# Softmax attention: two float16 parts, operands stacked by DMA from transposed q and k, 64-row score pairs, values in half blocks

### What is the reference?

```python
EMBED, H, KV = 512, 32, 8
D = EMBED // H          # 16
REP = H // KV           # 4
xq = (x @ wq + bq).reshape(B, S, H, D)
xk = (x @ wk + bk).reshape(B, S, KV, D)
xv = (x @ wv + bv).reshape(B, S, KV, D)
q = _rope(xq, cos, sin)
k = _rope(xk, cos, sin)
k = jnp.repeat(k, REP, axis=2)
v = jnp.repeat(xv, REP, axis=2)
scores = jnp.einsum('bqhd,bkhd->bhqk', q, k) / jnp.sqrt(jnp.float32(D))
probs = jax.nn.softmax(scores.astype(jnp.float32), axis=-1)
out = jnp.einsum('bhqk,bkhd->bqhd', probs, v).reshape(B, S, E)
...
x = x + _L1_attn_ref(_layernorm(x, axis=-1), ...)   # B = 2, S = 1024
```

### What does the change do?

q and k are scaled by a bound worked out from the largest weight, transposed once by TensorE in the projection (five transposes for each tile of rows), and kept as a high and a low float16 part. The stacks are three products, 48 rows, and are put together in both partition halves by DMA alone: 12 DMAs for a unit's queries, 6 for each half of a key head, 8 for the maxima. Both passes issue their matmuls as pairs on rows 0 to 63 and 64 to 127. The second pass has three psum banks, and the block of values goes in two halves of 256 columns between the score pairs. The transposes of the maxima and of the result borrow a slot of the first pass.

```diff
-NSPLIT = 6
-KS = NSPLIT * HD
+NPROD = 3
+KS = NPROD * HD
 HALF = P // 2
+QF = QK * HD // P
 VW = 32
+
+S_TOP, S_ONE, ROPE_GROWS = 2.0 ** 13, 2.0 ** 15, 1.5
...
+        QKT = psum[:, 6:8, :].rearrange("p a n -> p (a n)")[:, 0:QF * P]
+
         def qkv_pe(pe):
             phase = "att"
+            pe.wait_ge(sem("att_top"), 1)
+            pe.matmul(bank[7][:, 0:2], ones[:, :], w_top[:, :], start=True, stop=True).then_inc(sem("att_bound"), 1)
             transpose_pe(pe, phase, 0, 0, True, PRJ_XT[0])
             pe.wait_ge(sem("att_lo"), KC)
+
+            def turn(t, s):
+
+                pe.wait_ge(sem("att_qk"), t + 1)
+                if not fixed_below(t, 1):
+                    pe.wait_ge(sem("qk_lo"), t)
+                for f in range(QF):
+                    mm = pe.transpose(QKT[:, f * P:(f + 1) * P],
+                                      qk[:, s, 8 * f:8 * f + 8, :].rearrange("p h d -> p (h d)"), ident[:, :])
+                mm.then_inc(sem("qk_turned"), 1)
...
                 product_pe(pe, PRJ_Q[s][:, :], s, wq_hi, wq_lo, 0, 512)
+                if not first:
+                    turn(t - 2, s)
                 product_pe(pe, PRJ_KV[s][:, 0:256], s, wq_hi, wq_lo, 512, 768).then_inc(sem("used"), 1)
             tiles(pe, None, 0, tile)
+            turn(NT - 2, 0)
+            turn(NT - 1, 1)
...
+            def turned(t):
+
+                act.wait_ge(sem("qk_turned"), t + 1)
+                if fixed_below(t, 1):
+                    act.wait_ge(sem("att_scale"), 1)
+                act.activation(qkt_hi[:, :, t, :], QKT.rearrange("p (f n) -> p f n", f=QF), ACT.Copy,
+                               scale=s_up[:, 0:1]).then_inc(sem("qk_hi"), 1)
...
+        def weight_top_dve(dve, chain):
+
+            dve.wait_ge(sem("att_loaded"), ATT_LOADED)
+            chain(dve.tensor_reduce(w_top[:, :], stage[:, WQKV[0]:WQKV[1]].rearrange("p (a n) -> p a n", a=2), AX,
+                                    ALU.max, apply_absolute_value=True))
+            chain(dve.tensor_tensor(w_top[:, :], w_top[:, :], w_top[:, :], ALU.mult))
+            chain(dve.tensor_reduce(b_top[:, :], bqkv[:, 0:QK * HD], AX, ALU.max, apply_absolute_value=True))
+            dve.sem_inc(sem("att_top"), 1)
...
+            def low(t):
+
+                dve.wait_ge(sem("qk_hi"), t + 1)
+                dve.scalar_tensor_tensor(qkt_lo[:, :, t, :], QKT.rearrange("p (f n) -> p f n", f=QF), s_up[:, 0:1],
+                                         qkt_hi[:, :, t, :], ALU.mult, ALU.subtract).then_inc(sem("qk_lo"), 1)
...
-        ST = [bank[4], bank[5]]
-        PV = bank[6]
-        TR = bank[7]
-        TRB = TR[:, :].bitcast(BF16)
+        ST = [bank[4], bank[5], bank[6]]
+        PV = bank[7]
         SPAN = 2 * TB * 2
         UNITS = 4 * KV
-        TURNS = 5
         PAIR = 2
+        AHEAD = 12
+        PARTS = 2
+        Q_COPIES, K_COPIES, ROW_COPIES = 16 * 12, 16 * 6, 16 * 8
+        Q_HI, Q_LO = (0, 2 * HD, HALF, HALF + 2 * HD), (HD, HALF + HD)
+        K_HI, K_LO = (0, HD, HALF, HALF + HD), (2 * HD, HALF + 2 * HD)
...
+                if i == 0:
+                    pe.wait_ge(sem("k_in"), K_COPIES * (2 * kv + d // 2 + 1))
+                    pe.wait_ge(sem(f"q_in{d % 2}"), Q_COPIES * (2 * kv + d // 2 + 1))
+                if i < 2:
+                    if not fixed_below(u, 1):
+                        pe.wait_ge(sem("max_read"), 16 * u + (i - 1))
+                elif i == 2:
+                    pe.wait_ge(sem("max_read"), 16 * u + 2)
+                elif i == 3:
+                    if not fixed_below(u, 3):
+                        pe.wait_ge(sem("out_read"), u - 2)
+                    elif u > 0:
+                        pe.wait_ge(sem("nmt_ready"), u)
+                    else:
+                        pe.wait_ge(sem("max_read"), 2)
+                else:
                     pe.wait_ge(sem("max_read"), 16 * u + (i - 1))
-                pe.matmul(SB[t % 2][:, 0, :], qst[0:HALF, d % 4, j, t * P:(t + 1) * P],
-                          kst[0:HALF, d // 2 % 2, 0:512], start=True, stop=True)
-                pe.matmul(SB[t % 2][:, 1, :], qup[HALF:P, d % 2, j, t * P:(t + 1) * P],
-                          kup[HALF:P, d // 2 % 2, :], start=True, stop=True).then_inc(sem("score2"), 1)
-
-            def maxima(kv, d):
+                S = SB[slot_of(d, i)]
+                for hf in range(2):
+                    r0 = HALF * hf
+                    pe.matmul(S[:, hf, :], qst[r0:r0 + KS, d % 4, j, t * P:(t + 1) * P],
+                              kst[r0:r0 + KS, d // 2 % 2, hf * 512:(hf + 1) * 512], start=True, stop=True)\
+                      .then_inc(sem("score2"), 1)
...
+            def turns(kv, d):
+
                 u = 4 * kv + d
-                if not exists(u, UNITS):
+                if not exists(u, UNITS + 3):
                     return
-                pe.wait_ge(sem("nm_ready"), u + 1)
-                if fixed_below(u, 2):
-                    pe.wait_ge(sem("stack_sb"), stacks_done(kv, d + 1, 0))
+                if fixed_below(u, UNITS):
+                    pe.wait_ge(sem("max_read"), 16 * u + 1)
+                elif type(u) is not int:
+                    pe.wait_ge(sem("max_read"), 16 * u + 1)
                 else:
-                    pe.wait_ge(sem("out_read"), u - 1)
-                apart(pe, sem("apart_pe"))
-                pe.transpose(TRB[0:2 * PAIR * TB, 0:P], nm[:, :, :].rearrange("p a c -> p (a c)"), identb[:, :])\
-                  .then_inc(sem("nm_ps"), 1)
-
-            def values(kv, st):
+                    pe.wait_ge(sem("max_read"), 16 * UNITS)
+                    pe.wait_ge(sem("out_read"), u - 3)
+                S = SB[d % 2]
+                if exists(u - 1, UNITS):
+                    pe.wait_ge(sem("nm_ready"), u)
+                    apart(pe, sem("apart_pe"))
+                    pe.transpose(S[:, 0, :].bitcast(F16)[0:2 * PAIR * TB, 0:P], nm[:, :, :].rearrange("p a c -> p (a c)"),
+                                 identh[:, :]).then_inc(sem("nm_ps"), 1)
+                if exists(u - 3, UNITS):
+                    pe.wait_ge(sem("pv_sb"), u - 2)
+                    for i in range(4):
+                        mm = pe.transpose(S[:, 1, i * P:(i + 1) * P], pvs[:, i * P:(i + 1) * P], ident[:, :])
+                    mm.then_inc(sem("out_turned"), 1)
...
+                parts = PARTS if kt else 1
+                if part >= parts:
+                    return
+                n = 512 // parts
+                last = part == parts - 1
                 for i in range(4):
-                    mm = pe.matmul(PV[32 * i:32 * i + 32, :], vst[:, d // 2 % 2, kt, :], pp[:, 4 * (st % 2) + i, :],
-                                   start=(kt == 0), stop=(kt == TB - 1), tile_position=(0, 32 * i))
-                mm.then_inc(sem("pv_step"), 1)
-
-            def turn_out(kv, d):
-                u = 4 * kv + d
-                if not exists(u, UNITS):
+                    mm = pe.matmul(PV[32 * i:32 * i + 32, part * n:(part + 1) * n], vst[:, d // 2 % 2, kt, :],
+                                   pp[:, 4 * (st % 2) + i, part * n:(part + 1) * n],
+                                   start=(kt == 0), stop=(kt == TB - 1 and last), tile_position=(0, 32 * i))
+                if last:
+                    mm.then_inc(sem("pv_step"), 1)
...
+            def scores(kv, st, j):
+
+                g, d, kt = SPAN * kv + st, st // TB, st % TB
+                if not exists(g, SPAN * KV):
                     return
-
-                if exists(u + 3, UNITS):
-                    pe.wait_ge(sem("stack_sb"), stacks_done(kv, d + 3, 0))
-                elif u == UNITS - 3:
-                    pe.wait_ge(sem("stack_sb"), TURNS * 2 * KV)
-                elif u == UNITS - 2:
-                    pe.wait_ge(sem("nmt_ready"), UNITS)
-                else:
-                    pe.wait_ge(sem("out_read"), UNITS - 1)
-                pe.wait_ge(sem("pv_sb"), u + 1)
-                for i in range(4):
-                    mm = pe.transpose(TR[:, i * P:(i + 1) * P], pvs[:, i * P:(i + 1) * P], ident[:, :])
-                mm.then_inc(sem("out_turned"), 1)
+                q = 4 * st + 2 * j
+                if kt == 0 and j == 0:
+                    pe.wait_ge(sem("rows_in"), ROW_COPIES * (4 * kv + d + 1))
+                if q > 0:
+                    pe.wait_ge(sem("probs"), 4 * SPAN * kv + (q - 1))
+                elif not fixed_below(kv, 1):
+                    pe.wait_ge(sem("probs"), 4 * SPAN * kv)
+                for hf in range(2):
+                    r0 = HALF * hf
+                    pe.matmul(ST[(q + hf) % 3][:, :], kst[r0:r0 + KS + 2, d // 2 % 2, kt * P:(kt + 1) * P],
+                              qst[r0:r0 + KS + 2, d % 4, j, hf * 512:(hf + 1) * 512], start=True, stop=True)\
+                      .then_inc(sem("score1"), 1)
 
             def step(kv, st):
-                if (e := at_step(st, -15, 16)) is not None:
-                    keys(kv, e)
```

(168 more changed lines are left out.)

231 lines of the change are left out of this document (85 added, 146 removed).

### Where does the old version spend its time?

How to read it: one execution, slowest core, us unless ns; L and a number is a source line. 1 busy time by engine, 2 the same in 40 slices (tenths; PEclk the granted TensorE clock), 3 DMA queues, 4 the chain that set the end, 5 groups by cost and what they waited for, 6 DMA issues and landing times.

```text
span 3669.1 us, 69427 instructions
## 1 busy us (share of the span) xinstructions
PE 3416.0 (93%) x22236; PEld 2226.9 (61%) x22236; DVE 2156.3 (59%) x3414; ACT 1529.9 (42%) x2674; POOL 1142.8 (31%) x1269
## 2 busy tenths in 40 slices
PE   6799999999999999999999999687769999999976
PEld 5577777777777777777777777465642222222224
DVE  4555554554554555555555555646777777777746
ACT  2322323323323233233233232134328877877864
POOL 2243333333333233233243332223442222222204
PEclk9899999999999999999999999889879999999988
DMA  1200000000000000000000000100000000000001
GB/s 70 77 17 17 28 18 17 30 16 17 30 16 21 26 16 29 19 16 29 19 16 29 19 16 29 48 34 1 0 9 12 13 12 12 12 13 12 12 4 47
DMA packets 33678, 80.16 MB, mean 22 GB/s; under 512 B 6032, under 2 KB 11856, under 8 KB 29104
## 3 DMA queue, kind: packets, MB, share of 16 engines
q1 hardware_dynamic: 33008, 77.00, 6.5%
q10 hardware_dynamic: 576, 2.10, 0.1%
HBM read 60.99 MB, written 8.39 MB: 19 GB/s over the span
## 4 chain that ended last, share of the span: by engine, by line
PE 81%; ACT 7%; issue 5%; DVE 3%; POOL 2%; DMA 1%; ACTq 1%; DVEq 0%; SPq 0%; POOLq 0%
PE psum L647 18%; PE psum L632 18%; PE psum L708 10%; PE psum L402 6%; PE psum L1548 5%; PE psum L1509 5%; ACT pp L1588 4%; PE psum L694 3%; PE psum L728 3%; PE psum L689 3%; PE psum L730 3%; PE psum L1480 2%; PE psum L678 1%; PE psum L378 1%; PE psum L1466 1%
## 5 line engine op out<-in xcount | busy, mean ns | idle before, releaser
L1630 DVE TENSOR_REDUCE m<-psum 128x1 f32<-128x1024 f32 x512 | 602.5, 1220 | 199.2 <-PE psum L1482 199.2
L1588 ACT ACTIVATE pp<-psum 128x512 f32<-128x512 f32 x1024 | 557.3, 597 | 146.8 <-PE psum L1548 130.8
L796 ACT ACTIVATE kvt<-psum,w_down 128x512 f32<-128x512 f32 x256 | 176.2, 688 | 1000.2 <-PE psum L647 1000.2
L913 DVE TENSOR_TENSOR x<-psum,x 128x512 f32<-128x512 f32 x512 | 346.0, 689 | 177.3 <-PE psum L708 170.3
L924 DVE SCALAR_TENSOR_TENSOR y<-gate,at 128x512 f32<-128x512 f32 x128 | 142.9, 1116 | 520.2 <-ACT at L814 520.2
L1548 PE MATMUL psum<-qst,kst 98*128 98x512 bf16 x1024 | 355.2, 389 | 36.5 <-ACT pp L1588 19.6
L959 POOL TENSOR_TENSOR w_lo<-w_raw,w_hi 128x512 f16<-128x512 f32 x131 | 153.0, 1179 | 648.7 <-ACT w_hi L764 638.3
L1548 PEld LDWEIGHTS psum<-qst,kst 98*128 98x128 bf16 x1024 | 88.5, 96 | 412.2 <-ACT pp L1588 399.8
L647 PE MATMUL psum<-w_lo,xa_hi 128*128 128x256 f16 x2048 | 310.0, 274 | 0.0
L647 PE MATMUL psum<-w_hi,xa_lo 128*128 128x256 f16 x2048 | 307.3, 273 | 0.0
L647 PE MATMUL psum<-w_hi,xa_hi 128*128 128x256 f16 x2048 | 307.2, 273 | 0.0
(11 more groups left out here) (251 smaller groups left out, 6118.3 us busy)
## 6 DMA issues: line engine op xcount, KB each, us to landing
w_raw<-in_w_heads SPq DMA_DIRECT2D x33, 1024.0 KB, 4.7
ow_raw<-in_ow_heads SPq DMA_DIRECT2D x32, 256.0 KB, 2.6
qup<-qst SPq DMA_DIRECT2D x64, 128.0 KB, 2.2
x<-in_x SPq DMA_DIRECT2D x4, 1024.0 KB, 14.1
dt_tab<-in_decay SPq DMA_DIRECT2D x32, 128.0 KB, 2.0
x_kept<-x SPq DMA_DIRECT2D x1, 4096.0 KB, 16.1
x_in<-x_kept SPq DMA_DIRECT2D x4, 1024.0 KB, 9.1
out_x<-x SPq DMA_DIRECT2D x2, 2048.0 KB, 7.3
```

The source lines that it names most:

```text
L796: act.activation(kvt[:, r, 2 * half:2 * half + 2, :, :], PKV[half].rearrange("p (c a n) -> p c a n", c=2, a=2), ACT.Silu, scale=w_down[:, ...
L913: dve.tensor_tensor(x[:, tt, :], OUTP[c % 2][:, :], x[:, tt, :], ALU.add)\
L1588: act.activation(pp[:, 4 * (st % 2) + i, :], ST[i % 2][:, :], ACT.Exp, scale=0.25)\
L1630: dve.tensor_reduce(m1[:, i // TB, i % TB:i % TB + 1], SB[i % 2].rearrange("p h n -> p (h n)"), AX, ALU.max).then_inc(sem("max_read"), 1)
```

### What were the times without the change?

| | |
|---|---|
| median time | 3673.49 us |
| fastest of the runs | 3669.93 us |
| the profiled execution's own time | 3670.96 us |
| its span | 3669.1 us |
| busy over the whole span, PE / DVE / ACT / POOL | 93% / 59% / 42% / 31% |
| attention after its projection, first kst memset to last second-pass block | 2694.7 to 3551.1 us |
| mean granted clock of PE | 0.969 |

### Did it help?

Change in run time: -2.3%.

| | before | after |
|---|---|---|
| median time | 3671.71 us | 3587.56 us |
| ratio (95% interval) | | 0.9772 (0.9752 to 0.9791) |
| span of the profiled execution | 3669.1 us | 3587.1 us |

What follows compares the result with a forecast made beforehand. VectorE's maxima were to bound attention's step at 2.65 to 2.7 us. From 3673 us, minus 128 (attention) and 12 (start), plus 14 (projection), 8 (weight bound, last tiles) and 6 (DMA waits), gave 3561; predicted 3560 us, range 3515 to 3615.

Steps and rivals of the forecast that it cites:

- the mechanism in its first half: Attention: engines wait for in-order TensorE, VectorE 128.9 and ScalarE 94.4 of 530 us; the change shortens TensorE's queue.
- The engine named as the next limit: Attention after the change: VectorE, whose two maxima take 2.35 us a step, was to bound the step.
- two allowances of 8 and 6 us: Added costs: 8 us for weight bound, its small operations and last tiles; 6 us for waits on sync-engine DMA issues.
- TensorE's own step: Attention: TensorE's work per step was put at about 2.2 us before the change and 1.8 us after.
- no engine is the limit by itself: Attention before: a 3.18 us step against VectorE's 2.35 and ScalarE's about 2.2 plus 0.3 us; the rest waits for TensorE.
- The step of attention: Attention: 3.18 us falls to 2.65 to 2.7 us, VectorE's 2.35 plus some 0.3 us; 256 steps save 128 us.
- The projection: Projection: five transposes, a ScalarE and a VectorE pass per tile add 0.9 us for each of 16 tiles, 14 us.
- The start: Start of attention: the first unit's stacks can be copied during the projection, about 12 us less.
- The bound on the weights: Weight bound, its chain of small operations and the projection's last tiles: some 8 us more together.
- The DMA waits: Sync engine's DMA issues for keys and maxima come close to their deadlines: 6 us allowed for waits.
- The way to the other side: Attention: shorter matmuls lower TensorE's clock, 1.8 us work becomes 3.6, kernel about 3790 us; slower by over 2%: chance 0.05.

### Why was the prediction right, and where it was not?

**The main cause.** The kernel is 84 us faster because in attention ScalarE and VectorE wait much less for TensorE's scores. Before, ScalarE was busy 649.37 us of attention's 814; after, 664.38 us of 711. So its time without work fell by 118 us while its work grew by 15. TensorE had made it wait: two score blocks in a row spanned 0.61 us and a block of values 1.07 us, in one queue. Three things in the change shorten what lies between two exponentials, and with each left out alone the changed kernel (3587.56 us) got slower: with two psum banks for the pairs in place of three it took 3827.95 us, with the two blocks of the second pass in a row 3665.41 us, with whole blocks of values 3640.57 us. In the first and the last TensorE's work stays as it is, but for fewer weight loads in the last, so it counts when the work is done and not only how much it is. The pairing is the piece without which little is left: without it attention takes 785.3 us, so that 28 of its 102 us remain, and the kernel is 0.2% faster than before. It also shortens TensorE's work, and without it PE was busy 97% of attention (95% before the change), so how much of its 78 us is less work and how much is less waiting stays open. The three prices, 371 us together, are no shares of attention's gain of 102 us: the two-bank kernel refills its banks pair by pair, and the kernel before did it block by block. What the dropped stack copies of ScalarE and stack transposes of TensorE gave (41.8 and 25.8 us busy in 530 us of attention before) was not measured alone.

**The time.** 3560 us was forecast with 3515 to 3615 us, and 3588 us came. The direction was right, and so was the mechanism in its first half: the waits for TensorE shrank. The engine named as the next limit was not the one. The distance of 28 us is smaller than the misses in it: attention fell short by 26 us, the projection cost 10 more and the start gave 3 less, while two allowances of 8 and 6 us came to 2.9 us. That the allowances covered 11 us of the misses is luck.

**TensorE's own step, taken as 2.2 us before and 1.8 us after.** The prediction gave two second-pass blocks at 0.61 us and a block of values at 1.07 us as the source. Twice the one and once the other are 2.29 us, and the two first-pass tiles of a step, 0.39 us each, are not in that sum. PE was busy 773.72 / 256 = 3.02 us a step before and 627.52 / 256 = 2.45 us after. Both hold waits inside overlapping matmuls, so TensorE's need lies below them: two blocks in a row of the kernel before, for one, spanned 0.88 us where the second waited for an exponential. But no run shows the 2.2 and 1.8 us, and "no engine is the limit by itself" put TensorE too far from its limit: with the pairing left out it was busy 2.97 us of a step of 3.07 us.

**The step of attention, forecast 2.65 to 2.7 us, measured 2.78 us.** This term was mis-sized: 128 us forecast, 102 measured. The prediction took ScalarE's four exponentials at the old 2.2 us and named VectorE's maxima as the next limit. The diff moves the scale from a number to a tile, `e_scale[:, 0:1]`, and that made an exponential 686 ns where it was 597. ScalarE became the busiest engine, at 2.60 us a step and 93% of attention, against 2.38 us for VectorE. ScalarE's work per step stayed as large as before: what the dropped stack copies had freed, the slower exponentials took back. With the scale as a number again the kernel took 3560.81 us and a step 2.66 us. That this equals the forecast of 3560 us is again in part luck, as the projection's miss stands in it. The profile of the kernel before already held the price, in another layer, where an activation of the same shape takes its scale from the tile `w_down`:

```profile
L796 ACT ACTIVATE kvt<-psum,w_down 128x512 f32<-128x512 f32 x256 | 176.2, 688 | 1000.2 <-PE psum L647 1000.2
L1588 ACT ACTIVATE pp<-psum 128x512 f32<-128x512 f32 x1024 | 557.3, 597 | 146.8 <-PE psum L1548 130.8
```

The Trainium skill, "ScalarE: Activation LUTs", section "What ACT_TABLE_LOAD costs", says that each operand of the form [128,1] adds about 93 ns to an activation; this case's trace agrees, with 686 - 597 = 89 ns.

**The projection, forecast 14 us more, measured 24 us.** The sum added the new passes to VectorE's busy time, 0.9 us a tile. A tile grew from 4.6 us (2639.05 - 2634.45 between two starts of the same transposes) to 6.4 us (2704.06 - 2697.63 between two starts of the same VectorE pass). The missed part is an order: the five transposes stood in TensorE's queue ahead of the 256-wide product, they waited for VectorE's last pass, and VectorE then waited 1.8 us for that product. With the transposes behind the product a tile took 5.16 us and the kernel 3568.97 us.

**The start, forecast 12 us less, measured 9.** From the last product to the first score it took 20.7 us before and 11.7 after. The first copies of queries and keys start at 2681.9 and 2689.5 us, during the projection, as forecast. What is left is mostly the two last tiles, whose transposes, ScalarE pass and VectorE pass run one after the other on one psum region.

**The bound on the weights, forecast 8 us with the last tiles, measured 2.9 us ahead of the first product.** The last tiles are in the 11.7 us above.

**The DMA waits, forecast 6 us.** TensorE waited 10.6 us in eight waits for a key copy. They lie inside attention's 102 us, and what they cost there was not measured alone.

**The way to the other side** was a fall of the granted clock with shorter matmuls, to about 3790 us. It didn't come: 0.99 in attention, as before. A low clock in attention does occur in a near relative of this kernel: with both second-pass blocks on the lower 50 rows, one after the other, three of four runs took 4136 us, with the clock at 0.50 throughout attention in the profiled one.

### What carries over to other kernels?

When two engines hand small buffers back and forth, add up for each the time from its release of a buffer to the next filled one: a third buffer, a pair issued at once, or a long block cut in two can each be worth what that time exceeds the cover. Then add up each engine's whole queue for a step too: here the queue with unpaired blocks filled 97% of attention, and without the pairing the other pieces gained 28 of attention's 102 us. In a diff, look at every operand that turns from a number into a tile, and take the instruction's price anew, above all on the engine that will set the pace. Work added to an in-order queue belongs behind whatever the engine that releases it is waiting for.

### What did the runs show of the hardware?

While the first pass runs alone and waits for VectorE, the granted clock is at half in the kernel before (0.51 from 2694 to 2737 us, PE busy 18.90 of 43 us) and after (0.50 from 2728 to 2757 us, PE busy 14.69 of 29 us); with the second pass it rises in both, to 0.99 over attention. With the second pass's matmuls on 50 rows, one at a time, it stayed at 0.50 from 2780 to 3880 us, with PE busy 1090 of 1100 us, so in this trace a busy TensorE did not come with the high clock. Part of that share is the low clock itself: a matmul of the second pass took 618 ns there and 387 ns in the changed kernel. With the same matmuls in the same order on 114 rows the clock was 1.00, in a kernel all of whose ten runs took 3662 to 3668 us.

Whether the height of the matmuls made that difference is not shown. Three of the four runs on 50 rows had a mean clock of 0.822 over the program, the fourth took 3818.01 us with 0.916, so the low level isn't certain in that kernel, and the two kernels ran on different chips. The Trainium skill, "TensorE: Matmul & The Clock Gate", section "What's actually happening", says that the share of clock pulses passed is set by how busy the PE has been recently. With the profile's busy time as the measure, the stretch on 50 rows doesn't agree, with 1090 of 1100 us at 0.50, and the measurement decides.
